# Context attention of layer 1 with its output scaled first and its norms one tile a step, and top-k's output side one step later

### What is the reference?

```python
def _L0_xattn_ref(x, context, ...):         # "top-k"; 4 heads of 32
    scores = einsum('bthd,bghd->bhtg', x @ Wq, context @ Wk) / sqrt(32)
    topv, topi = jax.lax.top_k(scores, 32)
    attn = zeros_like(scores).at[..., topi].set(softmax(topv))
    c_t = einsum('btg,bgd->btd', attn.mean(axis=1), context @ Wv)
    scale_in, shift_in = split(c_t @ W_film_in + b_film_in)
    x = layernorm(x, g, b) * (1 + mod_gate * scale_in) + mod_gate * shift_in
    scale_out, shift_out = split(c_t @ W_film_out + b_film_out)
    ...
def _L1_xattn_ref(x, context, ...):         # "L1x"; 16 heads of 8
    Qp = x @ Wq + bq
    K, Q, V = _l2norm(context @ Wk + bk), _l2norm(Qp), context @ Wv + bv
    attn = softmax(einsum('bhqd,bhkd->bhqk', Q, K) * SCALE)
    x = einsum('bhqk,bhkd->bqhd', attn, V).reshape(B, Nq, 128) @ Wo + bo + Qp
    return (x - mean(x)) / sqrt(var(x) + eps) * ln_gamma + ln_beta

x = _layernorm(x + _L0_xattn_ref(...))      # layer 0
x = _layernorm(x + _L1_xattn_ref(...))      # layer 1: two norms in a row
```

### What was edited?

In L1x, VectorE divides by the softmax sums before it multiplies queries and keys by their norms (`output_scaled` now stands ahead of that multiply, which waits for GpSimd). TensorE's weighted sums of a tile are cut in halves, one ahead of the output projection and one behind it. The two layer norms are no longer worked off for four tiles together in every fourth step: each step takes one tile's statistics, one tile's centring and scaling, and a second tile's statistics; only the powers on GpSimd still go by four tiles. The last normalisation goes from VectorE to ScalarE, for which GpSimd makes its shift. Eight steps are added at the end to drain the norms.

In top-k, the weighted sum, the context product and what comes of them go from one step behind the scores to two, with one more buffer for V and one more step at the end. The programs of TensorE, ScalarE and GpSimd are reordered: the output side of an older tile is interleaved with the projections of a newer one. VectorE takes the reciprocal of the sums behind the second round's maxima instead of ahead of them.

```diff
+                if two_norms:
+                    i, u = n - 6, n - 10
+                    if has(i):
+                        if i >= GL:
+
+                            at(pool, r_ready, i - GL)
+                        pool.tensor_tensor(xb[:, i % GL, :], tile(X, i), bet[:], ALU.add).then_inc(xb_ready, 1)
+                    if has(i) and i % GL == 0:
+                        g = i // GL
+                        at(pool, var_eps1, g)
+                        pool.tensor_tensor(nrs1[g % 2][:], nve1[:], core.neghalf[:, 0:GL], ALU.pow).then_inc(rstd1, 1)
+                    if has(u) and u % GL == 0:
+                        g = u // GL
+                        at(pool, var_eps, g)
+                        if g >= 2:
+
+                            at(pool, finished, GL * (g - 2) + GL - 1)
+                        pool.tensor_tensor(nrs2[g % 2][:], nve2[:], core.neghalf[:, 0:GL], ALU.pow).then_inc(rstd, 1)
+                        at(pool, rstd, g)
+                        pool.tensor_tensor(nm2[g % 2][:].unsqueeze(2), nmv2[g % 2][:, :, 0:1], nrs2[g % 2][:].unsqueeze(2), ALU.mult).then_inc(centre2, 1)
+                        at(pool, centre2, g)
+                        pool.tensor_scalar(nm2[g % 2][:], nm2[g % 2][:], -1.0, None, ALU.mult).then_inc(shift2, 1)
...
+                def attended(parts=(True, True)):
...
                     if small:
...
-                        for c in range(C):
+                        for c in range(0 if parts[0] else C // 2, C if parts[1] else C // 2):
                             for j in range(J):
                                 last = pe.matmul(outT_ps[j * R:(j + 1) * R, c * T:(c + 1) * T], U[t % 3][0:K, 2, c * J + j, :],
                                                  PTs[1 - p][:, j, c, :], start=True, stop=True)
-                        last.then_inc(outT_psum, 1)
+                        if parts[1]:
+                            last.then_inc(outT_psum, 1)
...
+                if form == "bounded" and tail:
+                    attended((True, False))
                 if output:
                     projected()
                 if form == "bounded" and tail:
-                    attended()
+                    attended((False, True))
...
+                if two_norms:
+                    u = n - 11
+                    if has(u):
+                        at(act, shift2, u // GL)
+                        act.activation(tile(X, u), tile(rm, u % RING), ACT.Identity, bias=nm2[u // GL % 2][:, u % GL:u % GL + 1],
+                                       scale=nrs2[u // GL % 2][:, u % GL:u % GL + 1]).then_inc(finished, 1)
...
+                def output_scaled():
+                    at(dve, o_psum, d)
+                    po = o_ps.rearrange("t n (g d) -> t n g d", g=G)
+                    ov = oSs[p][:].rearrange("t (n g) d -> t n g d", g=G)
+                    rv = rz[:].rearrange("t (n g) -> t n g", g=G)
+                    dve.reciprocal(rv.unsqueeze(3), po[:, :, :, Dh:Dh + 1]).then_inc(z_ready, 1)
+                    at(dve, z_ready, d)
+                    dve.tensor_tensor(ov, po[:, :, :, 0:Dh], rv.unsqueeze(3).to_broadcast([T, H // G, G, Dh]),
+                                      ALU.mult).then_inc(o_ready, 1)
+
+                if output and form == "bounded":
+                    output_scaled()
                 if front and form == "bounded":
                     u = U[f % 3]
                     at(dve, norm_ready, f)
...
+                    e, i = n - 3, n - 7
+                    if has(e):
+                        at(dve, y_read, e + 1)
+                        if e >= 2:
+                            at(dve, mean_var1, e - 2)
+                        dve.bn_stats(nst1[e % 2][:], tile(kept, e)).then_inc(stats1, 1)
+                    if has(i):
+                        g = i // GL
                         at(dve, rstd1, g)
...
+                        dve.scalar_tensor_tensor(out=tile(rm, i % RING), in0=tile(kept, i), scalar=nmv1[g % 2][:, i % GL, 0:1], in1=gam[:],
+                                                 op0=ALU.subtract, op1=ALU.mult).then_inc(centred, 1)
+                    if has(e):
+                        at(dve, stats1, e)
+                        dve.bn_aggr(nmv1[e // GL % 2][:, e % GL, :], nst1[e % 2][:]).then_inc(mean_var1, 1)
+                    if has(i):
+                        g = i // GL
+                        at(dve, centred, i)
+                        at(dve, xb_ready, i)
+                        dve.scalar_tensor_tensor(out=tile(rm, i % RING), in0=tile(rm, i % RING), scalar=nrs1[g % 2][:, i % GL:i % GL + 1],
+                                                 in1=xb[:, i % GL, :], op0=ALU.mult, op1=ALU.add).then_inc(r_ready, 1)
+                        at(dve, r_ready, i)
+                        if i >= 2:
+                            at(dve, mean_var, i - 2)
+                        dve.bn_stats(nst2[i % 2][:], tile(rm, i % RING)).then_inc(stats, 1)
+                    if has(e) and e % GL == GL - 1:
+                        at(dve, mean_var1, e)
...
+                        dve.tensor_scalar(nve1[:].unsqueeze(2), nmv1[e // GL % 2][:, :, 1:2], LN_EPS, None, ALU.add).then_inc(var_eps1, 1)
+                    if has(i):
+                        at(dve, stats, i)
...
+                        dve.bn_aggr(nmv2[i // GL % 2][:, i % GL, :], nst2[i % 2][:]).then_inc(mean_var, 1)
+                        if i % GL == GL - 1:
+                            at(dve, mean_var, i)
...
+                            dve.tensor_scalar(nve2[:].unsqueeze(2), nmv2[i // GL % 2][:, :, 1:2], LN_EPS, None, ALU.add).then_inc(var_eps, 1)
...
-                d, e = n - 1, n - 2
...
+                r, d, e = n - 1, n - 2, n - 3
...
                     at(pool, R.offset, d)
+                if has(r):
+
+                    at(pool, R.recip_ready, r)
+                    if r >= 1:
+                        at(pool, R.attnT_psum, r - 1)
+                    pool.tensor_tensor(diag[:], core.ident[:].unsqueeze(1).to_broadcast([T, H, T]),
+                                       rz[r % 2][:].unsqueeze(2).to_broadcast([T, H, T]), ALU.mult).then_inc(R.diag_ready, 1)
...
-                f, d, w = n + 1, n - 1, n - 3
...
+                if has(d):
+
+                    at(pe, R.diag_ready, d)
...
+                    for h in range(H):
+                        last = pe.matmul(aT_ps, P[d % 2][:, h, :], diag[:, h, :], start=h == 0, stop=h == H - 1)
+                    last.then_inc(R.attnT_psum, 1)
                 if has(f):
                     if f >= 1:
                         at(pe, R.xT_ready, f - 1)
                     pe.transpose(xT_ps, tile(X, f), core.ident[:]).then_inc(R.xT_psum, 1)
...
+                if has(d):
+                    at(pe, R.attnT_ready, d)
+                    pe.matmul(cT_ps, V[d % 4][:], aT[:], start=True, stop=True).then_inc(R.c_psum, 1)
                 if has(f):
                     at(pe, R.xT_ready, f)
...
                     pe.matmul(q_ps, wq[:], xT[:], start=True, stop=True)
                     pe.matmul(k_ps, wk[:], cs[f % 2][:], start=True, stop=True)
                     pe.matmul(v_ps, cs[f % 2][:], wv[:], start=True, stop=True).then_inc(R.proj_psum, 1)
+                if has(d):
+                    at(pe, R.c_ready, d)
+                    if d >= 1:
+                        at(pe, R.film_out, d - 1)
+                    pe.matmul(film_ps, cT[:], wf[:], start=True, stop=True).then_inc(R.film_psum, 1)
+                if has(w):
+
...
+                    pe.matmul(turn_ps, core.anti[:], tile(Y, w), start=True, stop=True).then_inc(turn_psum, 1)
+                if has(f):
...
                         last = pe.matmul(scores[:, h, :], qT[rows, :], kT[rows, :], start=False, stop=True)
                     last.then_inc(R.scores_psum, 1)
-                if has(d):
...
-                f, d, e, w = n + 1, n - 1, n - 2, n - 3
+                f, d, e, w = n + 1, n - 2, n - 3, n - 4
+                if has(e):
+                    at(act, R.film_psum, e)
+                    if e >= 1:
+
+                        at(act, R.y_ready, e - 1)
+                    act.activation(film[:], film_ps[:, 0:2 * D], ACT.Identity, scale=tmask[:, e:e + 1]).then_inc(R.film_ready, 1)
+                    act.activation(tile(FO, e), film_ps[:, 2 * D:4 * D], ACT.Identity, scale=tmask[:, e:e + 1]).then_inc(R.film_out, 1)
+                if has(d):
+                    at(act, R.attnT_psum, d)
+                    act.activation(aT[:], aT_ps, ACT.Copy).then_inc(R.attnT_ready, 1)
                 if has(f):
                     at(act, R.xT_psum, f)
                     act.activation(xT[:], xT_ps, ACT.Copy).then_inc(R.xT_ready, 1)
...
+                if has(d):
+                    at(act, R.c_psum, d)
+                    act.activation(cT[:], cT_ps, ACT.Copy).then_inc(R.c_ready, 1)
+                if has(n):
+                    at(act, R.negmax, n)
+                    if n >= 1:
+
+                        at(act, R.kept, n - 1)
```

(113 more changed lines are left out.)

18 lines of the change are left out of this document (removed).

### What does the profiler show before the change?

How to read it: one execution, slowest core, us unless ns; L and a number is a source line. 1 busy time by engine, 2 the same in 40 slices (tenths; PEclk the granted TensorE clock), 3 DMA queues, 4 the chain that set the end, 5 groups by cost and what they waited for, 6 DMA issues and landing times. The chain is left out here.

```text
span 2212.8 us, 36242 instructions; the slowest of 8 cores (2163.2 to 2212.8 us)
## 1 busy us (share of the span) xinstructions
PE 1544.6 (70%) x12476; PEld 1212.4 (55%) x12476; DVE 1279.5 (58%) x4569; ACT 779.7 (35%) x2165; POOL 763.7 (35%) x1068
## 2 busy tenths in 40 slices
PE   5989947777775764964448787764693764768668
PEld 4777735555553554942236666554592553556446
DVE  2577778777755645759944444546381945342332
ACT  2445534444443211632322333223460123323242
POOL 1799845555544423532321111111535010010300
PEclk9999965555567665986656767775795886877679
DMA  3000023210012035320020000009432002003000
GB/s 80 2 2 2 3 43 62 44 24 6 6 19 90 1 26 38 52 55 10 10 75 29 6 5 6 5 2 77 83 69 53 1 10 88 1 20 94 1 1 6
DMA packets 90390, 66.67 MB, mean 30 GB/s; under 512 B 28360, under 2 KB 84160, under 8 KB 89952
## 3 DMA queue, kind: packets, MB, share of 16 engines
q1 hardware_dynamic: 82160, 51.57, 13.2%
q0 software_dynamic: 5168, 11.91, 3.1%
q10 hardware_dynamic: 2880, 0.86, 0.2%
HBM read 52.49 MB, written 11.83 MB: 29 GB/s over the span
## 5 line engine op out<-in xcount | busy, mean ns | idle before, releaser
L440 POOL TENSOR_TENSOR L1x_ss<-L1x_ss,neghalf 128x2 f32<-128x2 f32 x32 | 22.6, 706 | 240.2 <-DVE L1x_ss L804 240.2
L3167 DVE MATCH_REPLACE8 topk_W<-topk_m,topk_W 128x120 f32<-128x120 f32 x384 | 98.3, 267 | 0.0
L1267 DVE TENSOR_REDUCE L0self_mpad<-L0self_bank 128x8 f32<-128x1024 f32 x64 | 75.3, 1219 | 29.1 <-PE L0self_bank L1096 29.1
L487 PE MATMUL L1x_bank<-L1x_q,L1x_k 32*120 32x128 f32 x1024 | 80.8, 304 | 0.3 <-ACT L1x_q L700 0.3
L1204 ACT ACTIVATE L0self_PT<-L0self_bank 128x1024 f32<-128x1024 f32 x64 | 65.5, 1024 | 41.6 <-PE L0self_bank L1111 41.6
L3161 DVE MAX8 topk_m<-topk_W 128x8 f32<-128x120 f32 x384 | 79.0, 267 | 0.0
L3007 POOL TENSOR_TENSOR topk_diag<-ident,topk_rz 128x512 f32<-128x512 f32 x32 | 33.2, 1039 | 124.1 <-DVE topk_rz L3172 124.1
L853 DVE COPY L1x_k<-L1x_bank 128x480 f32<-128x480 f32 x32 | 21.1, 658 | 95.0 <-PE L1x_bank L578 95.0
L1111 PE MATMUL L0self_bank<-L0self_mT,L0self_sel 32*128 32x128 f32 x1024 | 74.6, 284 | 0.8 <-DVE L0self_mT L1282 0.4
L3086 PE MATMUL topk_bank<-topk_wf,topk_cT 128*128 128x512 f32 x64 | 66.4, 1141 | 11.7 <-ACT topk_cT L3125 11.7
L487 PEld LDWEIGHTS L1x_bank<-L1x_q,L1x_k 32*120 32x120 f32 x1024 | 67.6, 199 | 11.8 <-issue 7.1
(11 more groups left out here) (848 smaller groups left out, 4926.4 us busy)
## 6 DMA issues: line engine op xcount, KB each, us to landing
toeplitz<-s4d_kernel SPq DMA_DIRECT2D x8, 1024.0 KB, 9.3
L2experts_table<-in_L_experts SPq DMA_DIRECT2D x8, 514.5 KB, 7.9
L3experts_table<-in_L_experts SPq DMA_DIRECT2D x8, 514.5 KB, 8.3
L0ffn_W<-in_L_experts_w SPq DMA_DIRECT2D x1, 4096.0 KB
L1ffn_W<-in_L_experts_w SPq DMA_DIRECT2D x1, 4096.0 KB
L0ffn_finished<-L0ffn_z SPq DMA_DIRECT2D x9, 256.0 KB
L1ffn_finished<-L1ffn_z SPq DMA_DIRECT2D x9, 256.0 KB
L0ffn_rows<-X SPq DMA_DIRECT2D x1, 2048.0 KB, 32.4
```

What stands on the lines that cost most here:

```text
L487: last = pe.matmul(scores[0:K, j, c * T:(c + 1) * T], k4[rows, c, :], q4[rows, c, :], start=True, stop=True)
L1267: dve.tensor_reduce(mpad[half][:, own, 0:4], scores[:, own, :].rearrange("t j (c k) -> t j c k", k=T), AX.X, ALU.max).then_inc(max_ready[h ...
L3167: dve.match_replace(W[:, h, :], m8[n % 2][:, q, h, :], W[:, h, :] if q else scores[:, h, :], TAKEN).then_inc(R.taken, 1)
```

### What were the times without the change?

| what | before |
|---|---|
| median of three runs | 2218.56 us (2210.21 to 2253.33) |
| the profiled execution's own time | 2214.62 us |
| its span on the slowest core (the cores: 2163.2 to 2212.8) | 2212.8 us |
| busy share of the span: PE, DVE, ACT, POOL | 70%, 58%, 35%, 35% |
| top-k: first and last start of a MAX8 in its later rounds | 319.2 and 634.3 us |
| L1x: first and last start of a score exponential | 1143.8 and 1477.1 us |

### What did the forecast say?

The prediction took VectorE to bound top-k, with TensorE's clock in doubt, and TensorE to bound context attention. From 2218.6 us it took 57 and 55, added 5 for the drain, and got 2112 us, range 2075 to 2165.

### Faster or slower?

Run time went down by 6.3%.

| what | before | after |
|---|---|---|
| median of four runs each | 2220.31 us (2210.21 to 2253.33) | 2077.51 us (2071.54 to 2083.51) |
| ratio, with its 95% interval | | 0.9372 (0.9312 to 0.9432) |
| the profiled execution's own time, its span | 2214.62, 2212.8 us | 2083.51, 2081.6 us |
| top-k, first to last start of a later-round maximum, median of the 8 cores | 316.1 us | 249.5 us |
| L1x, first to last start of a score exponential, median of the 8 cores | 332.7 us | 253.0 us |

The kernel is 142.8 us faster. The two stage readings, taken from one profiled execution of each kernel, fall by 66.6 and 79.7 us, 146.3 together, which accounts for it. Where runs of a kernel had a die at a lower clock, those runs are left out of the ratios and comparisons here, but not out of the medians.

What follows compares the result with a forecast made beforehand.

Steps and rivals of the forecast that it cites:

- The sum: Whole kernel: 2218.6 us less 57 in top-k, less 55 in context attention, plus 5 for longer drains, 2112 us.
- the drain: Ends of both stages: the longer emptying of both pipelines was to cost about 5 us.
- 69 us at most: Top-k: most that removing VectorE's wait could win, 32 x 2.15 us, as VectorE is then full; 57 us counted.
- The discount for TensorE's clock: Top-k: unless TensorE's clock rises from 0.56, some gain turns into waits on TensorE; 57 us counted of 69.
- VectorE's wait of 2.15 us a step for the softmax sums: Top-k: VectorE's reciprocal waits 51.5 us in 24 steps for sums ScalarE writes late; the change should remove it.
- the later reciprocal: Top-k: reciprocal put behind four more maxima, helping, with the later output side, to remove the 2.15 us wait.
- the forecast's ceiling: Top-k: at most 69 us to win over 32 steps, since VectorE is then full.
- 2.24 us a step or 72 us: Context attention: TensorE's three waits, 58.2 us in 26 steps, taken over 32 steps; 55 us counted as gain.
- The 17 us kept back: Context attention: 55 us counted of 72, because VectorE's norms now precede the biased rows in every step.
- 29.5 us for the scaled output: Context attention: TensorE's wait for the scaled output, 29.5 us in 26 steps, acted on by scaling before the norm's multiply.
- 19.2 for the biased rows: Context attention: TensorE's wait for the projections' biased rows, 19.2 us in 26 steps, acted on by one tile's norms a step.
- 9.5 for the copy ahead of the projection: Context attention: TensorE's wait for that copy, 9.5 us in 26 steps, acted on by half the weighted sums ahead of the projection.

### Why was the prediction right in its direction and short in its size?

The forecast was 2112 us, within 2075 to 2165; measured was 2077.51, faster as forecast and inside the range by little. The sum fell short of the 142.8 us by 36: about 25 in context attention, 10 in top-k and 2 in the drain.

**The main cause.** Two stages each lost waits in every one of 32 steps: top-k went from 316.1 to 249.5 us and context attention from 332.7 to 253.0 (first to last maximum, first to last exponential). With the new top-k alone and the old context attention, the kernel took 2144.64 us, a ratio of 0.9627. In top-k the gain is that the output side works one step later, interleaved with a newer tile's projections (the two were not tried apart); in context attention most of it is that VectorE scales the output ahead of the norm's multiply. That reorder alone, in the old context attention, took the stage from 332.7 to 281.9 us; taken out of the changed kernel, it lengthened the stage by 64.7 us.

**Top-k: right in the end, for half of the reason.** The forecast had VectorE full after the change and 69 us at most, and counted 57; 66.6 came, and VectorE is busy 207.65 of 210 us. The discount for TensorE's clock was not needed. Its granted clock rose from 0.56 to 0.75, but the step does not hang on that: a step of the changed kernel with the clock at 0.50, TensorE's lower level, and TensorE busy 7.55 us took 7.92 us, and one at 0.97 with 4.19 us busy took 7.91. But the forecast took VectorE's wait of 2.15 us a step for the softmax sums as the thing that sets the step, and the later reciprocal as part of the cure. With the reciprocal moved alone the stage took 315.1 us, nothing gained, and with it put back in the changed stage 249.5, nothing lost. What set the old step was a ring between TensorE and ScalarE, in which the output side of one tile stood ahead of the next tile's projections; VectorE's wait was only where the ring showed. One turn of it took 10.77 us with the clock at 0.50 and 9.35 at 0.68, the difference being what TensorE was busy longer (8.30 and 6.87 us). Moving the output side to an older tile cut the ring. That the gain came out near the forecast's ceiling is partly luck: VectorE's own busy time ends the gain whatever cuts the wait. By an estimate from these steps, TensorE at its full clock (4.19 us busy instead of 8.30) would have brought the old ring to 6.7 us, under VectorE's 7.9 too; the new order has no need of it.

**Context attention: the term that was mis-sized.** The forecast took its gain from TensorE's idle time alone, 2.24 us a step or 72 us, and counted 55 us of those. The stage gave 79.7, more than all of those 72. TensorE's idle time fell from 2.24 to 0.83 us a step (23.45 us over 28.2 steps), 1.41 won, or 44 us over 31 steps (windows of 280 and 230 us inside the stage). The rest is TensorE's own busy time for the same instructions: 8.51 us a step before (221.70 us over 26 steps of 10.75), 7.32 after (206.55 over 28.2 steps of 8.15), 1.19 a step, or 37 us, beside a granted clock that went from 0.76 to 0.87 in these windows. The failing step is that busy time was taken for a floor: the sum had no term for it. The 17 us kept back because the norms stand ahead of the biased rows in every step were well sized: TensorE still waits 0.56 us a step, 17 us, for those rows.

The Trainium skill, "Trainium Kernel Development and Optimization", section Performance Expectations, calls matmul busy time a bad metric for how close a kernel is to roofline, because matmuls are pipelined. The trace agrees on the metric, as the busy time of the same work shrank by 1.19 us a step; of pipelining as the reason no run here shows anything.

**Is the clock a cause of its own?** Busy time goes with the granted clock within the old kernel too. Two of its cores in the same window of context attention, core 0 and core 5:

```profile
1180.00:1430.00 250.00, 191.45 (x1948) 153.56 (x1946) 122.24 (x454) 79.24 (x138) 38.03 (x59) 0.78 0.02 5
...
1180.00:1430.00 250.00, 197.46 (x1912) 157.97 (x1911) 119.21 (x446) 78.77 (x138) 37.92 (x58) 0.73 0.02 5
```

With stages of 329.2 and 335.5 us that is 8.13 us busy a step at 0.78 and 8.55 at 0.73. At that rate a rise from 0.76 to 0.87 is worth about 0.9 of the 1.19 us, an estimate from two cores that puts most of the 37 us down to the clock. What raised the clock is less sure. With 6 products repeated in every step of the old context attention, and no wait taken away by design, the granted clock's median over the cores rose from 0.75 to 0.775 and the stage went from 332.7 to 327.2 us. That points to a clock that follows TensorE's work, which closing the waits raised; the rise is small, and the ranges of the two stages overlap, so this is not shown. The Trainium skill, "TensorE: Matmul & The Clock Gate", section on the HAM clock gate, says that "the default state is throttled, and activity releases the throttle"; the direction of this run, 0.75 to 0.775 with more products, agrees.

**The three parts of context attention.** The forecast gave each part one wait: 29.5 us for the scaled output, 19.2 for the biased rows, 9.5 for the copy ahead of the projection. The halves of the weighted sums were right: without them the stage is 13.0 us longer. The norms were overrated: with them in fours again the stage is only 15.7 us longer, since norms one tile a step still hold up the biased rows in every step (15.8 us in 28 steps). The scaling was underrated. With the scaling last again and the rest as changed, the step is 2.1 us longer, not 1.13. One part is that in every fourth step the old kernel's wait for the biased rows had mostly hidden it: with the norms spread, TensorE waits 1.5 us for it in each step. The other is busy time: 8.32 us a step at a clock of 0.78, where the changed kernel has 7.32 at 0.87.

**The drain** was put at 5 us; from the last maximum to the last output of top-k it grew from 13.3 to 14.9 us, and from the last exponential to the last normalised tile of context attention from 19.7 to 21.1, 3 us together.

### What carries over to other kernels?

- When a busy engine waits once a step, ask whether its wait sets the step or only shows a ring of two other engines; follow one turn of the timeline, compare turns at two granted clocks, and move the producer's place in the order before the consumer's.
- In an in-order engine, an operation whose input is ready should not stand behind one that waits for another engine: that reorder alone was worth 50.8 us here, more than the rebuilt norms and the split sums.
- Waits of one step overlap, so a part's worth is not its row in the list of waits; and where TensorE's granted clock is under its full one, its busy time is no floor.

### What did the runs show of the hardware that was not expected?

- TensorE's granted clock rose in top-k from 0.55 to 0.57 (all cores, 340 to 620 us) to 0.72 to 0.77, although its busy share of the stage fell from 76% to 72% (189.86 of 250 us, 151.00 of 210). Its matmul records per microsecond rose from 3.7 to 4.6 (914 in 250 us, 971 in 210): a busy share at two clocks is not the same amount of work.
- One operation of GpSimd became slower without being changed. The first row is of the kernel before, the second of the changed one (minimum, median, maximum in ns):

```profile
L3012 POOL TENSOR_TENSOR topk_film<-topk_film,topk_bf x32: 722/724/727, 336.3 to 646.3; 128x256 f32<-128x256 f32 x32
```

```profile
L3064 POOL TENSOR_TENSOR topk_film<-topk_film,topk_bf x32: 721/1090/1094, 350.0 to 591.7; 128x256 f32<-128x256 f32 x32
```

In the changed kernel it runs beside VectorE's masking of the exponentials, as these two rows show:

```profile
452.75 0.66 DVE L3254 SCALAR_TENSOR_TENSOR topk_P<-topk_W,topk_ex 128x480 f32<-128x480 f32 x1
452.90 1.09 POOL L3064 TENSOR_TENSOR topk_film<-topk_film,topk_bf 128x256 f32<-128x256 f32 x1 [2.00 <-ACT topk_film L3161]
```

Over the eight cores of the changed kernel, the 240 executions that overlap the masking took 1036 to 1097 ns and the 16 that don't took 721 to 724. The longer time goes with the overlap in every case, but no run moved one of the two alone, and GpSimd is not what ends the step here.
